# First attention layer: query squares of four heads folded in 32 lanes each and summed in one set of passes; keys normalised in place

## The chip, the cores and the metric

The kernel runs on one core of a Trainium2 chip. The metric is the device time of one launch in microseconds. The kernel before takes 1428.17 us, the median of 3 runs (1426.55 to 1432.24). A core has five engines that each run their own queue of instructions in order: PE (matrix products, with its weight loads shown as PEld), DVE, ACT and POOL (element work), and SP (here only DMA issues). They wait for each other through semaphores.

## The reference, cut to what matters

Two layers act on x, of shape 4 x 256 x 512. Each is attention to a context of 4 x 64 rows, gated and added to x, and then a feed-forward part, gated and added. Only the first layer's attention is touched by the change:

```python
q = (latents @ Wq).reshape(bsz, q_len, HEADS, HEAD_DIM)...   # 32 heads of 128
k = (kv @ Wk)...  ;  v = (kv @ Wv)...                        # 8 key heads; kv = context and latents, 320 rows
q = rms_norm(q, q_norm_w);  k = rms_norm(k, k_norm_w)        # x * rsqrt(mean(x*x) + EPS) * w
probs = softmax(q . k / sqrt(128));  out = probs @ v;  out @ Wo
```

The mean of squares of each query row (over the 128 numbers of a head) is what the change computes in another way.

## The kernel before, in words

**Groups, slots, units.** Eight groups of four heads share a key head. A group has eight slots, two for each of the four batches, and a slot handles one unit: two heads of one batch, as four score tiles of 128 rows by 320 keys (j = 0 to 3). Slots run as a software pipeline written out by hand. In a slot, PE does for different units: the scores j 0 and 1 of unit u, the transposes of the probabilities of unit u-1, the query projection of a head for half of all rows (number k = u+4), in even slots the transposes of keys, the transposes of the context's probabilities (written `transposes(v, s, [2])`), the scores j 2 and 3, the output projection of unit u-3, the values of unit u-1, at the end of odd slots the sums of squares, and the projection of keys and values. The first group's slots -1 fill the pipeline; groups 1 to 6 are a loop.

**Hi and lo.** Every operand is split into a rounded high half and the rest, and a product is three matmuls (`three`, L301 to L303). So for each PSUM bank ACT writes a high half (`qT_hi` L719, `pT_hi` L694, `oT_hi` L730) and DVE subtracts it for the low half (`qT_lo` L821, `pT_lo` L800, `pc` L805, `oT_lo` L860).

**Squares of the queries.** The transposed query of a head is a bank of 128 numbers by 512 rows. ACT squares it (`query_square`, L333) in two instructions of 64 lanes each, so that both halves of a head lie in the same 64 lanes of `sq`; the second head of a pair takes the other 64 lanes. POOL adds the two halves (`query_fold_pool`, L325). PE multiplies the sum with `pair_ones` (`query_sums`, L342), which gives the sums of two heads for 512 rows as four small matmuls (8 records in the trace). DVE turns them into a mean with epsilon (`query_var`, L350), and POOL raises it to the power -1/2 (`query_norm_pool`, L317) into `rq`. The scale `rq` enters the bias `nb` (DVE, L781) and the exponentials (ACT, L682). After the exponentials DVE takes reciprocals of the sums (`rs`, L790), and POOL multiplies the probabilities by them in two halves (`probs` L468 and, for the context's columns, `pctx` L470).

**Keys.** DVE copies raw keys to `k_raw` (L872), ACT takes sums of their squares (L745), and POOL writes the normalised keys to `k_norm` (L482, L485, L490), which PE transposes (L617 to L619).

**Weights.** SP loads pieces of 256 KB into two raw buffers; POOL and ACT split them into halves (POOL L408, L410, L432).

Of the kernel before, what the change touches and what calls it, by code (L numbers as in the profile page):

```python
# [31 lines left out]
def build(nc, x, ctx_in, mask, g_xattn, g_ffn, wq, wo, wkv, qn, kn, rw, rb, eb, fw, fb, out):  # L32
    with ExitStack() as ctx:
# [32 lines left out]
        identb = sb("identb", [P, P], BF16)  # L66
        ones = sb("ones", [P, 1])
        ones_row = sb("ones_row", [1, P])
        pair_ones = sb("pair_ones", [P, 2])
        mhalf = sb("mhalf", [P, 8])  # L70
# [27 lines left out]
        sq = sb("sq", [P, 2, 512])  # L98
        k_raw = sb("k_raw", [P, 3, HD])
# [3 lines left out]
        rq_var = sb("rq_var", [P, 4, 2])  # L103
# [7 lines left out]
        bmask = sb("bmask", [P, 2, CTX])  # L111


# [6 lines left out]
        with ExitStack() as first:  # L120
            def sb0(name, shape, dt=F32):
                return first.enter_context(nc.sbuf_tensor(name, shape, dt))
            kT = [sb0(f"kT_{n}", [P, BATCH, SEQ + CTX], F32R) for n in ("hi", "lo")]
            vx = [sb0(f"vx_{n}", [P, BATCH, 2, HD], F32R) for n in ("hi", "lo")]

            probs = sb0("probs", [P, 2, 4, SEQ + CTX])
            pT = [sb0(f"pT_{n}", [P, 2, 512], F32R) for n in ("hi", "lo")]
            pctx = sb0("pctx", [P, 2, 2, 2, CTX])
            pc = sb0("pc", [P, 512], F32R)
            oT = [sb0(f"oT_{n}", [P, 2, HPG, SEQ], F32R) for n in ("hi", "lo")]  # L130
            vc_dup = sb0("vc_dup", [P, BATCH, HD], F32R)
            vc_raw = sb0("vc_raw", [CTX, 2, HD])
# [13 lines left out]
        fwb = sb("fwb", [P, DM], BF16)  # L146
        fwm = sb("fwm", [P, 3, DM // QBLK])
# [11 lines left out]
        gate_set = sem("gate_set")  # L159
        kw_set = sem("kw_set")  # L160
# [25 lines left out]
        class Layer:  # L186
            def __init__(self, l):
# [28 lines left out]
                self.sq_sum = s("sq_sum")  # L216
                self.ssq_mm = s("ssq_mm")
# [92 lines left out]

        def query_norm_pool(pool, L, g, s):

            p = query_pair(g, s)
            if s % 2 and exists(p, PAIRS_Q):
                half, head = (s // 4 + 1) % 2, s % 4 - 1
                pool.wait_ge(L.ssq_var, p + 1)
                pool.tensor_tensor(rq[:, head:head + 2, half * 4:half * 4 + 4], rq_var[:, :, :].rearrange("p t h -> p h t"),  # L317
                                   mhalf[:, :].rearrange("p (h t) -> p h t", h=2), ALU.pow).then_inc(L.rq_ready, 1)
# [26 lines left out]
        def query_var(dve, L, g, s, src):  # L345

            p = query_pair(g, s)
            dve.wait_ge(L.ssq_mm, p + 1)
            wait(dve, L.rq_ready, p)
            dve.tensor_scalar(rq_var[:, :, :].rearrange("p t h -> p (t h)"), src, 1.0 / HD, L.eps, ALU.mult, ALU.add)\  # L350
                .then_inc(L.ssq_var, 1)
# [52 lines left out]
        def attn_pool(pool, L):  # L404
# [41 lines left out]
            def slot(g, s):  # L446
# [13 lines left out]
                if at(g, s, -1, 6) or at(g, s, 0, 0):  # L460
                    query_norm_pool(pool, L, *before(g, s))
                query_fold_pool(pool, L, g, s)
                if exists(u, UNITS):
                    for h in range(2):
                        pool.wait_ge(L.rs_ready, u * 2 + (h + 1))
# [4 lines left out]
                        pool.tensor_tensor(pctx[:, par, :, h, :], p2[:, :, 256:320], r2.to_broadcast([P, 2, CTX]), ALU.mult)\  # L470
# [6 lines left out]
                if exists(n, BATCH * GROUPS):  # L477
                    todo = [0, 1] if s % 2 == 0 else [2] if context_slot(s) else []
                    for i in todo:
# [10 lines left out]
                        pool.tensor_tensor(k_norm[:, i, :], k_raw[:, i, :], rk[:, i:i + 1].to_broadcast([P, HD]), ALU.mult)\  # L490
                            .then_inc(L.kn_ready, 1)
                if s == 1:
                    weights(g, s)
                if s == 2:
# [5 lines left out]
        def attn_pe(pe, L):  # L500
# [15 lines left out]
            def transposes(v, s, js):  # L516
# [5 lines left out]
                for j in js:  # L522
# [7 lines left out]
                    else:  # L530
                        for qt in range(2):
                            mm = pe.transpose(bank[:, qt * P:(qt + 1) * P],
                                              pctx[:, par, qt, :, :].rearrange("p h k -> p (h k)"), ident[:, :])
# [47 lines left out]
            def slot(g, s):  # L581
# [20 lines left out]
                if exists(k, UNITS):  # L602
# [3 lines left out]
                    wait(pe, L.q_lo, k - 1 if filling(g) else k)  # L606
                    if not filling(g):
                        wait(pe, L.kv_free, n * 3 + (0 if even else 1), NB * 3)
                    project_q(g, k, s)
                    if at(g, s, -1, 6) or at(g, s, 0, 0):  # L610
                        query_sums(pe, L, *before(g, s), o_bank[1])
# [22 lines left out]
                if exists(v, UNITS) and not values_last(g, s):  # L634
                    if even:
                        wait(pe, L.ssq_var, query_pair(g, s - 1) + 1, PAIRS_Q)
                    else:
# [8 lines left out]
                if not even and exists(k, UNITS) and not sums_a_slot_late(g, s):  # L646
                    wait(pe, L.o_lo, g * SLOTS + (s - 1))
                    query_sums(pe, L, g, s, o_bank[1])
                if exists(n, NB):
                    gn = g if s < 2 else g + 1  # L650
                    pe.wait_ge(L.a_conv, gn * 6 + 2)
                    if even or context_slot(s):
                        if not filling(g):
                            wait(pe, L.q_lo, k + 1, UNITS)
                        wait(pe, L.kv_free, n * 3 + (0 if even else 1))
# [4 lines left out]
                if values_last(g, s):  # L660
                    wait(pe, L.ssq_var, query_pair(g, s - 1) + 1)
# [4 lines left out]
        def attn_act(act, L):  # L666
            def slot(g, s):
# [48 lines left out]
                if exists(k, UNITS):  # L716
# [3 lines left out]
                    query_square(act, L, g, s)  # L720
# [4 lines left out]
                t_high([2])  # L725
# [37 lines left out]
        def attn_dve(dve, L):  # L763
            def slot(g, s):
# [52 lines left out]
                t_low([0, 1])  # L817
                if exists(k, UNITS):
# [5 lines left out]
                    if at(g, s, -1, 6) or at(g, s, 0, 0):  # L824
                        query_var(dve, L, *before(g, s), o_bank[1][:, 0:8])
                inverse_sum(0)
# [6 lines left out]
                t_low([2])  # L833
                if exists(u, UNITS):
                    biases([2, 3])
# [25 lines left out]
                if not even and exists(k, UNITS) and not sums_a_slot_late(g, s):  # L861
                    query_var(dve, L, g, s, o_bank[1][:, 0:8])
# [25 lines left out]
        def attn1_sp(sp, L):  # L888
# [16 lines left out]
            def slot(g, s):  # L905
# [7 lines left out]
                if at(g, s, -1, 3):  # L913
                    moe_load(sp, 1)
                for i in range(WT):
# [308 lines left out]
        def attn1_dve(dve, L):  # L1224
            misc = o_bank[1]

            def slot(g, s):
# [19 lines left out]

                if exists(u, UNITS):
# [157 lines left out]
        def context_rows(i):  # L1406

            return late_rows[:, HT * DM:(HT + 1) * DM] if i else pctx[:, :, :, :, :].rearrange("p a q h k -> p (a q h k)")
# [304 lines left out]
        def weight_columns(pe, i):  # L1713
            pe.wait_ge(w_quant, i + 1)
# [169 lines left out]
        N_CONST = 12  # L1884
# [11 lines left out]
        def constant_loads(sp):  # L1896
# [4 lines left out]
            sp.dma_start(bmask[:, :, :], mask.rearrange("a b (t p) k -> p (a b t) k", p=P)).then_inc(mask_in, 16)  # L1901
# [16 lines left out]
        def _(pool):  # L1918
# [6 lines left out]
            pool.memset(ones_row[:, :], 1.0).then_inc(const_set, 1)  # L1925
# [4 lines left out]
            pool.wait_ge(const_set, 10)  # L1930
            pool.affine_select(out=ident[:, :], in_=ident[:, :], compare_op=ALU.not_equal, fill=1.0, base=0,
                               pattern=[[-1, P]], channel_multiplier=1).then_inc(const_set, 1)
            pool.wait_ge(const_set, 11)
            pool.tensor_copy(identb[:, :], ident[:, :]).then_inc(const_set, 1)
            attn_pool(pool, layers[0])
            norm_pool(pool, 1, [1])
            attn1_pool(pool, layers[1])
# [12 lines left out]
        def _(dve):  # L1950
# [6 lines left out]
            dve.wait_ge(mask_in, 16)  # L1957
# [58 lines left out]
```

## Time and profile before

| | |
|---|---|
| median of 3 runs | 1428.17 us |
| profiled execution, its own time | 1428.51 us |
| its span, first to last instruction | 1426.7 us |
| mean granted clock of PE | 0.978 of full speed |
| busy: PE, PEld | 1338.1 us (94%), 1140.4 us (80%) |
| busy: DVE, ACT, POOL | 971.4 (68%), 858.4 (60%), 865.8 us (61%) |

Busy time is the union of an engine's instructions. PE's matmuls overlap, so their start times, not their durations, tell how fast they follow each other. The idle time before an instruction and what released it are inferred from semaphores. The first layer's attention lies between about 20 and 870 us of the span.

### The profile page before, as it was taken

The page shows a single profiled execution, that of the slowest core. Times are in us where ns is not written, and L with a number is a line of the kernel's source. Part 1 is how long each engine was busy: PE and PEld are TensorE (multiplying, and loading weights), DVE is VectorE, ACT ScalarE, POOL GpSimd, SP SyncE. Part 2 cuts the span into 40 slices and gives each one's busy share as a digit, 9 for nine tenths or more (in the row PEclk, how much of TensorE's full clock was granted, in tenths as well). Part 3 has the DMA queues.
Part 4 walks back from the last instruction along what each step waited for, and adds up shares of the span by engine and source line. Part 5 has one row for each costly group of instructions (what it writes and reads, how often), then busy time and mean ns, then how long its engine had stood idle before and what let it go on. Part 6 is the DMA issues. An engine that isn't in the chain of part 4 may idle for free.

```text
span 1426.7 us, 26111 instructions
## 1 busy us (share of the span) xinstructions
PE 1338.1 (94%) x7590; PEld 1140.4 (80%) x7592; DVE 971.4 (68%) x2406; ACT 858.4 (60%) x2246; POOL 865.8 (61%) x1059
## 2 busy tenths in 40 slices
PE   5899999999999999999999988799999999999954
PEld 4788888888888888888888866677888888888741
DVE  5456565666565656655565667579877777877898
ACT  3565566566565565665655652566777777677641
POOL 5585485575575575665764554457766767667452
PEclk9999999999999999999999999899999999999976
DMA  4010010010010010110110010111211111111001
GB/s 127 9 53 23 1 60 16 0 59 15 21 38 15 24 42 7 37 29 7 37 37 15 24 32 22 38 45 45 67 39 42 51 44 51 44 37 51 8 1 59
DMA packets 27877, 49.01 MB, mean 34 GB/s; under 512 B 4145, under 2 KB 4401, under 8 KB 27826
## 3 DMA queue, kind: packets, MB, share of 16 engines
q1 hardware_dynamic: 27826, 48.38, 11.1%
q8 instruction: 25, 0.41, 0.1%
q14 instruction: 26, 0.21, 0.0%
HBM read 46.27 MB, written 2.10 MB: 34 GB/s over the span
## 4 chain that ended last, share of the span: by engine, by line
PE 79%; DVE 11%; ACT 3%; POOL 3%; issue 2%; DMA 1%; DVEq 0%; SPq 0%; ACTq 0%; POOLq 0%
PE q_bank L301 9%; PE q_bank L303 9%; PE q_bank L302 9%; PE d_bank L301 6%; PE d_bank L303 6%; PE d_bank L302 6%; PE o_bank L301 4%; PE o_bank L303 3%; PE o_bank L302 3%; PE s_bank L1034 3%; PE t_bank L528 3%; PE s_bank L301 3%; PE s_bank L303 2%; PE s_bank L302 2%; PE o_bank L342 2%
## 5 line engine op out<-in xcount | busy, mean ns | idle before, releaser
L468 POOL TENSOR_TENSOR probs<-probs,rs 128x512 f32<-128x512 f32 x128 | 133.4, 1042 | 197.9 <-DVE rs L790 197.9
L682 ACT ACTIVATE probs<-s_bank,nb,rq 128x320 f32<-128x320 f32 x256 | 156.5, 618 | 159.3 <-DVE nb L781 159.3
L301 PE MATMUL q_bank<-xT_lo,wq_hi 128*128 128x512 f32 x480 | 196.5, 409 | 6.0 <-DVE vc_lo L879 3.9
L302 PE MATMUL q_bank<-xT_hi,wq_lo 128*128 128x512 f32 x480 | 190.6, 397 | 0.0
L303 PE MATMUL q_bank<-xT_hi,wq_hi 128*128 128x512 f32 x480 | 190.5, 397 | 0.0
L317 POOL TENSOR_TENSOR rq<-rq_var,mhalf 128x8 f32<-128x8 f32 x64 | 105.6, 1650 | 96.3 <-DVE rq_var L350 96.3
L325 POOL TENSOR_TENSOR sq<-sq 128x512 f32<-128x512 f32 x64 | 82.6, 1291 | 118.0 <-ACT sq L333 117.9
L821 DVE TENSOR_TENSOR qT_lo<-q_bank,qT_hi 128x512 fp32r<-128x512 f32 x60 | 41.5, 692 | 164.6 <-ACT sq L333 164.6
L333 ACT ACTIVATE sq<-q_bank 64x512 f32<-64x512 f32 x240 | 142.2, 593 | 9.1 <-PE t_bank L342 6.0
L301 PEld LDWEIGHTS q_bank<-xT_lo,wq_hi 128*128 128x128 f32 x480 | 90.7, 189 | 30.0 <-DVE vc_lo L879 6.1
L777 DVE TENSOR_REDUCE nmx<-s_bank 128x1 f32<-128x320 f32 x256 | 112.9, 482 | 2.0
L303 PEld LDWEIGHTS q_bank<-xT_hi,wq_hi 128*128 128x128 f32 x480 | 90.7, 189 | 21.9
L302 PEld LDWEIGHTS q_bank<-xT_hi,wq_lo 128*128 128x128 f32 x480 | 91.0, 190 | 18.8
L301 PE MATMUL d_bank<-wo_lo,oT_hi 128*128 128x512 f32 x252 | 99.9, 396 | 0.4 <-POOL wo_lo L432 0.3
L303 PE MATMUL d_bank<-wo_hi,oT_hi 128*128 128x512 f32 x252 | 99.5, 395 | 0.0
L302 PE MATMUL d_bank<-wo_hi,oT_lo 128*128 128x512 f32 x252 | 99.2, 393 | 0.0
L694 ACT CAST pT_hi<-t_bank 128x512 fp32r<-128x512 f32 x128 | 68.9, 592 | 49.3 <-PE t_bank L528 49.3
L1288 DVE TENSOR_TENSOR vw_lo<-o_bank,vw_hi 64x512 fp32r<-64x512 f32 x128 | 87.6, 685 | 3.0 <-ACT vw_hi L1190 1.3
L301 PE MATMUL s_bank<-kT_lo,qT_hi 128*128 128x320 f32 x256 | 86.4, 337 | 1.2 <-DVE qT_lo L821 1.2
L1195 ACT CAST qT_hi<-q_bank 128x512 fp32r<-128x512 f32 x60 | 35.2, 586 | 81.6 <-PE q_bank L303 81.6
L800 DVE TENSOR_TENSOR pT_lo<-t_bank,pT_hi 128x512 fp32r<-128x512 f32 x128 | 82.2, 683 | 1.0 <-ACT pT_hi L694 1.0
L1190 ACT CAST vw_hi<-o_bank 64x512 fp32r<-64x512 f32 x128 | 74.5, 582 | 8.4 <-PE o_bank L303 7.4
(349 smaller groups left out, 4209.0 us busy)
## 6 DMA issues: line engine op xcount, KB each, us to landing
raw_a<-in_wq SPq DMA_DIRECT2D x64, 256.0 KB, 2.6
raw_a<-in_wkv SPq DMA_DIRECT2D x32, 256.0 KB, 2.7
raw_o<-in_wo SPq DMA_DIRECT2D x32, 256.0 KB, 2.8
raw_o<-in_wo SPq DMA_DIRECT2D x8, 512.0 KB, 3.9
raw_a<-in_wo SPq DMA_DIRECT2D x8, 512.0 KB, 3.5
xs<-in_x SPq DMA_DIRECT2D x8, 256.0 KB, 4.9
out<-xs SPq DMA_DIRECT2D x8, 256.0 KB, 2.1
fwv<-in_fw SPq DMA_DIRECT2D x4, 256.0 KB, 2.8
```

The costliest lines, as they stand in the source:

```text
L301: pe.matmul(dst, lhs[0], rhs[1], start=start, stop=False)
L302: pe.matmul(dst, lhs[1], rhs[0], start=False, stop=False)
L303: return pe.matmul(dst, lhs[0], rhs[0], start=False, stop=stop)
L317: pool.tensor_tensor(rq[:, head:head + 2, half * 4:half * 4 + 4], rq_var[:, :, :].rearrange("p t h -> p h t"), mhalf[:, :].rearrange("p (h ...
L325: pool.tensor_tensor(sq[:, 0, :], sq[:, 0, :], sq[:, 1, :], ALU.add).then_inc(L.sq_sum, 1)
L333: ins = act.activation(sq[pos * 64:pos * 64 + 64, r, :], query_bank(g, s)[r * 64:r * 64 + 64, :], ACT.Square)
L468: pool.tensor_tensor(p2[:, :, 0:256], p2[:, :, 0:256], r2.to_broadcast([P, 2, 256]), ALU.mult)\
L682: act.activation(probs[:, par, j, 0:320], s_bank[j % 2][:, 0:320], ACT.Exp, bias=nb[:, par, j:j + 1], scale=rq[:, head, tile:tile + 1], ac ...
L777: dve.tensor_reduce(nmx[:, par, j:j + 1], s_bank[j % 2][:, 0:320], AX.X, ALU.max, negate=True)\
L800: dve.tensor_tensor(pT[1][:, j, :], bank[:, :], pT[0][:, j, :].bitcast(F32), ALU.subtract)\
L1190: ins = act.copy(hi, o_bank[0][rows, :])
L1288: ins = dve.tensor_tensor(lo, o_bank[0][rows, :], hi.bitcast(F32), ALU.subtract)
```

## The change

Four heads, instead of two, share one fold. Each head is squared in four instructions of 32 lanes and lies in its own 32 lanes of `sq`, which has four rows of 512 now. POOL adds 128x1024 and then 128x512. One pass of four small matmuls with `four_ones` gives the sums of four heads, in slots 3 and 7 (the very first two heads, in the filling slots, are summed alone). The powers stay two instructions of two heads each. On ACT the copies of the context's transposes come ahead of the squares. On DVE the reciprocals of the first half, the low half of the context's transposes and the second biases come ahead of the query's low half. Keys are copied to `k_norm` and scaled there. `pctx` has one buffer instead of two. To make room, the mask's tile, the bf16 identity and two tiles of the last layer lie over `sq`, so the mask is loaded and the bf16 identity made after the last fold of the first layer.

```diff
-        sq = sb("sq", [P, 2, 512])
-        k_raw = sb("k_raw", [P, 3, HD])
+        with ExitStack() as over_sq:
...
+            k_raw = sbs("k_raw", [P, 2, HD])
+            bmask = sbs("bmask", [P, 2, CTX])
+            identb = sbs("identb", [P, P], BF16)
...
+        sq = sb("sq", [P, 4, 512])
...
-            pctx = sb0("pctx", [P, 2, 2, 2, CTX])
+            pctx = sb0("pctx", [P, 2, 2, CTX])
...
+        def ends_four(g, s):
+            return s % 4 == 3 and not at(g, s, -1, 3) and exists(g * SLOTS + s + 4, UNITS)
...
+        def four_fold_pool(pool, L, g, s):
+            n = 1 if first_heads(g, s) else four_count(g, s)
+            lanes = slice(0, 64) if first_heads(g, s) else slice(64, P) if at(g, s, -1, 7) else slice(0, P)
+            pool.wait_ge(L.sq_done, g * SLOTS + s + 5)
...
+            pool.tensor_tensor(sq[lanes, 0:2, :], sq[lanes, 0:2, :], sq[lanes, 2:4, :], ALU.add).then_inc(L.sq_step, 1)
+            pool.wait_ge(L.sq_step, n)
+            pool.tensor_tensor(sq[lanes, 0, :], sq[lanes, 0, :], sq[lanes, 1, :], ALU.add).then_inc(L.sq_sum, 1)
...
+        def four_square(act, L, g, s):
+            pos = s % 4
...
+            for r in range(4):
+                ins = act.activation(sq[pos * 32:pos * 32 + 32, r, :], query_bank(g, s)[r * 32:r * 32 + 32, :], ACT.Square)
+            ins.then_inc(L.sq_done, 1)
+        def four_sums(pe, L, g, s, dst):
...
+            pe.wait_ge(L.sq_sum, n)
+            wait(pe, L.ssq_var, n - 1)
+            for i in range(4):
+                mm = pe.matmul(dst[:, 4 * i:4 * i + heads], sq[0:lanes, 0, i * P:(i + 1) * P],
+                               four_ones[0:lanes, 0:heads], start=True, stop=True)
...
                     for h in range(2):
+                        if h and ends_four(g, s):
+                            four_fold_pool(pool, L, g, s)
                         pool.wait_ge(L.rs_ready, u * 2 + (h + 1))
...
+                        if h == 0:
+                            wait(pool, L.t_mm, u * KT)
+                        pool.tensor_tensor(pctx[:, :, h, :], p2[:, :, 256:320], r2.to_broadcast([P, 2, CTX]), ALU.mult)\
                             .then_inc(L.pc_ready, 1)
-                if not sums_a_slot_late(g, s):
-                    query_norm_pool(pool, L, g, s)
+                if ends_four(g, s) and not sums_a_slot_late(g, s):
+                    four_norm_pool(pool, L, g, s, [0])
...
-                if not even and exists(k, UNITS) and not sums_a_slot_late(g, s):
+                if ends_four(g, s) and not sums_a_slot_late(g, s):
                     wait(pe, L.o_lo, g * SLOTS + (s - 1))
-                    query_sums(pe, L, g, s, o_bank[1])
+                    four_sums(pe, L, g, s, o_bank[1])
...
-                    query_square(act, L, g, s)
+                t_high([2])
+                if exists(k, UNITS):
+                    four_square(act, L, g, s)
...
-                t_high([2])
                 exps([2, 3])
...
-                            wait(dve, L.kn_ready, key_tile(g, s, i) - last_key_tile(s, i) + 1)
-                            dve.tensor_copy(k_raw[:, i, :], src[:, 0:HD])
+                            wait(dve, L.kt_mm, n)
+                            dve.tensor_copy(k_norm[:, i, :], src[:, 0:HD])
```

How the order moves, in slot 7 of group 0. POOL before the change (`probs` and `pctx` are the scaling by reciprocals, `sq` the fold, `rq` the powers):

```order
L325 TENSOR_TENSOR sq<-sq 128x512 [waits L0_sq_done]
L468 TENSOR_TENSOR probs<-probs,rs 128x2x256 [waits L0_rs_ready]
L470 TENSOR_TENSOR pctx<-probs,rs 128x2x64
L468 TENSOR_TENSOR probs<-probs,rs 128x2x256 [waits L0_rs_ready]
L470 TENSOR_TENSOR pctx<-probs,rs 128x2x64
L317 TENSOR_TENSOR rq<-rq_var,mhalf 128x2x4 [waits L0_ssq_var]
```

and POOL after it:

```order
L541 TENSOR_TENSOR probs<-probs,rs 128x2x256 [waits L0_rs_ready]
L545 TENSOR_TENSOR pctx<-probs,rs 128x2x64 [waits L0_t_mm]
L336 TENSOR_TENSOR sq<-sq 128x1024 [waits L0_sq_done]
L338 TENSOR_TENSOR sq<-sq 128x512 [waits L0_sq_step]
L541 TENSOR_TENSOR probs<-probs,rs 128x2x256 [waits L0_rs_ready]
L545 TENSOR_TENSOR pctx<-probs,rs 128x2x64
L377 TENSOR_TENSOR rq<-rq_var,mhalf 128x2x4 [waits L0_ssq_var]
```

The fold has moved from ahead of both halves of the probabilities to between them, and is two instructions; in slots 1 and 5 fold and powers are gone, and a second `rq` instruction follows the keys of slots 3 and 7.

ACT before the change, in the same slot (`qT_hi` is the query copy, `pc` the context's transposes):

```order
L719 CAST qT_hi<-q_bank 128x512 [waits L0_q_mm]
L333 ACTIVATE sq<-q_bank 64x512 x2
L697 CAST pc<-t_bank 64x256 [waits L0_t_mm]
L697 CAST pc<-t_bank 64x256
L682 ACTIVATE probs,sm<-s_bank,nb,rq 128x320 [waits L0_nb_ready,L0_t_mm]
```

and ACT after it:

```order
L798 CAST qT_hi<-q_bank 128x512 [waits L0_q_mm]
L776 CAST pc<-t_bank 64x256 [waits L0_t_mm]
L776 CAST pc<-t_bank 64x256
L348 ACTIVATE sq<-q_bank 32x512 x4
L761 ACTIVATE probs,sm<-s_bank,nb,rq 128x320 [waits L0_nb_ready,L0_t_mm]
```

The squares have moved behind the two context copies, and there are four of them ahead of the second pair of exponentials.

## Rows read from the trace of the kernel before

**Rows 1.** The page: busy time and share of each engine; shares of the chain.
```profile
PE 1338.1 (94%) x7590; PEld 1140.4 (80%) x7592; DVE 971.4 (68%) x2406; ACT 858.4 (60%) x2246; POOL 865.8 (61%) x1059
PE 79%; DVE 11%; ACT 3%; POOL 3%; issue 2%; DMA 1%; DVEq 0%; SPq 0%; ACTq 0%; POOLq 0%
```
**Rows 2.** Stretches: length, busy time by engine, granted clock, DMA share, GB/s.
```profile
204.00:308.00 104.00, 103.46 (x606) 90.34 (x606) 62.71 (x155) 63.11 (x177) 64.65 (x87) 1.00 0.08 26
...
52.40:74.07 21.67, 17.98 (x109) 15.52 (x110) 10.24 (x31) 12.46 (x36) 11.02 (x19) 1.00 0.00 1
```
**Rows 3.** Groups by form: count | busy us, mean ns | idle before, releaser.
```profile
L342 PE MATMUL o_bank<-pair_ones,sq 128*128 128x2 f32 x256 | 30.5, 241 | 0.4 <-POOL sq L325 0.4
...
L697 ACT CAST pc<-t_bank 64x256 fp32r<-64x256 f32 x128 | 46.7, 365 | 2.3 <-PE t_bank L532 0.9
...
L325 POOL TENSOR_TENSOR sq<-sq 128x512 f32<-128x512 f32 x64 | 82.6, 1291 | 118.0 <-ACT sq L333 117.9
...
L1572 POOL TENSOR_TENSOR qv<-qv,qa 128x1024 f32<-128x1024 f32 x2 | 4.7, 2362 | 6.9 <-DVE qa L1567 6.9
...
L408 POOL TENSOR_TENSOR wkv_hi<-raw_a,ones 128x512 fp32r<-128x512 f32 x16 | 16.6, 1041 | 4.2 <-DMA raw_a<-in_wkv 4.2
```
**Rows 4.** Timeline of PE, slot 7 of one group: start us, us, instruction, [idle before].
```profile
345.36 0.31 PE L301 MATMUL s_bank<-kT_lo,qT_hi 128*128 128x320 f32 x1
...
355.65 0.95 PE L342 MATMUL o_bank<-pair_ones,sq 128*128 128x2 f32 x8
356.47 0.36 PE L301 MATMUL q_bank<-wkv_lo,cT_hi 128*128 128x256 f32 x1
...
357.99 0.31 PE L301 MATMUL s_bank<-kT_lo,qT_hi 128*128 128x320 f32 x1
```
**Rows 5.** Timeline of ACT, the same slot.
```profile
350.11 0.58 ACT L719 CAST qT_hi<-q_bank 128x512 fp32r<-128x512 f32 x1 [0.95 <-PE q_bank L303]
350.72 1.20 ACT L333 ACTIVATE sq<-q_bank 64x512 f32<-64x512 f32 x2
```
**Rows 6.** Timeline of POOL, the same slot.
```profile
351.99 1.29 POOL L325 TENSOR_TENSOR sq<-sq 128x512 f32<-128x512 f32 x1 [4.54 <-ACT sq L333]
353.25 1.03 POOL L468 TENSOR_TENSOR probs<-probs,rs 128x512 f32<-128x512 f32 x1
354.25 0.39 POOL L470 TENSOR_TENSOR pctx<-probs,rs 128x128 f32<-128x128 f32 x1
```
**Rows 7.** Timeline of POOL, ACT and PE, slot 3 of the group.
```profile
298.62 2.56 POOL L432 TENSOR_TENSOR wo_lo<-raw_a,wo_hi 128x512 fp32r<-128x512 f32 x2
...
299.20 1.20 ACT L333 ACTIVATE sq<-q_bank 64x512 f32<-64x512 f32 x2
...
304.11 0.95 PE L342 MATMUL o_bank<-pair_ones,sq 128*128 128x2 f32 x8
```
**Rows 8.** Timeline of PE and DVE while the pipeline fills.
```profile
42.65 1.05 PE L342 MATMUL o_bank<-pair_ones,sq 128*128 128x2 f32 x8 [0.44 <-POOL sq L325]
52.40 0.41 PE L301 MATMUL s_bank<-kT_lo,qT_hi 128*128 128x320 f32 x1 [1.19 <-DVE qT_lo L821]
59.56 0.35 PE L301 MATMUL q_bank<-wkv_lo,xT_hi 128*128 128x256 f32 x1 [0.79 <-issue]
71.34 0.47 PE L301 MATMUL o_bank<-pT_lo,vx_hi 128*128 128x512 f32 x1 [2.57 <-DVE pc L805]
...
80.68 0.69 DVE L821 TENSOR_TENSOR qT_lo<-q_bank,qT_hi 128x512 fp32r<-128x512 f32 x1 [2.77 <-ACT sq L333]
...
81.71 0.38 PE L301 MATMUL q_bank<-wkv_lo,xT_hi 128*128 128x256 f32 x1 [1.35 <-POOL wkv_lo L410]
```
**Rows 9.** Timeline of POOL and PE, from slot 5 to slot 6.
```profile
331.52 1.04 POOL L468 TENSOR_TENSOR probs<-probs,rs 128x512 f32<-128x512 f32 x1 [1.70 <-DVE rs L790]
...
332.69 1.09 PE L528 MATMUL t_bank<-ident,probs 128*128 128x128 f32 x8
```

More of the change, by code:

```diff
@@ new lines, in four_square @@
+        def four_square(act, L, g, s):
+            pos = s % 4
+            if pos == 0:
+                wait(act, L.ssq_mm, 0 if filling(g) else g * 2 + s // 4 + 2)
+            for r in range(4):
+                ins = act.activation(sq[pos * 32:pos * 32 + 32, r, :], query_bank(g, s)[r * 32:r * 32 + 32, :], ACT.Square)
+            ins.then_inc(L.sq_done, 1)
+        def four_sums(pe, L, g, s, dst):
+            n = 1 if first_heads(g, s) else four_count(g, s)
+            lanes, heads = (64, 2) if first_heads(g, s) else (P, 4)
+            pe.wait_ge(L.sq_sum, n)
[3 more added lines that the diff above has]
+                               four_ones[0:lanes, 0:heads], start=True, stop=True)
+            mm.then_inc(L.ssq_mm, 1)
@@ new lines, in four_var @@
+        def four_var(dve, L, g, s, src):
+            n = 1 if first_heads(g, s) else four_count(g, s)
+            heads = 2 if first_heads(g, s) else 4
+            dve.wait_ge(L.ssq_mm, n)
+            wait(dve, L.rq_ready, 1 if at(g, s, -1, 7) else 0 if first_heads(g, s) else (g * 2 + (s + 4) // 4) * 2)
+            dve.tensor_scalar(rq_var[:, :, 0:heads], src.rearrange("p (t h) -> p t h", h=4)[:, :, 0:heads], 1.0 / HD,
+                              L.eps, ALU.mult, ALU.add).then_inc(L.ssq_var, 1)
@@ new lines, in four_norm_pool @@
+        def four_norm_pool(pool, L, g, s, heads):
+            n = 1 if first_heads(g, s) else four_count(g, s)
+            half = 0 if filling(g) else (s // 4 + 1) % 2
+            pool.wait_ge(L.ssq_var, n)
+            for head in heads:
+                pool.tensor_tensor(rq[:, head:head + 2, half * 4:half * 4 + 4],
+                                   rq_var[:, :, head:head + 2].rearrange("p t h -> p h t"),
+                                   mhalf[:, :].rearrange("p (h t) -> p h t", h=2), ALU.pow).then_inc(L.rq_ready, 1)
@@ L606, in slot @@
                     wait(pe, L.q_lo, k - 1 if filling(g) else k)
+                    wait(pe, L.sq_done, k - 1 if filling(g) else k)
                     if not filling(g):
@@ L634, in slot @@
                 if exists(v, UNITS) and not values_last(g, s):
-                    if even:
-                        wait(pe, L.ssq_var, query_pair(g, s - 1) + 1, PAIRS_Q)
-                    else:
+                    if s % 4 == 0:
+                        wait(pe, L.ssq_var, four_count(g, s - 1), FOURS_Q + 1)
+                    if not even:
                         wait(pe, L.kt_lo, n, NB)
@@ L654, in slot @@
                             wait(pe, L.q_lo, k + 1, UNITS)
+                            wait(pe, L.sq_done, k + 1, UNITS)
                         wait(pe, L.kv_free, n * 3 + (0 if even else 1))
@@ L817, in slot @@
                 t_low([0, 1])
+                inverse_sum(0)
+                t_low([2])
+                if exists(u, UNITS):
+                    biases([2, 3])
                 if exists(k, UNITS):
@@ L860, in slot @@
                     dve.tensor_tensor(lo, o_bank[sv % 2][:, :], hi.bitcast(F32), ALU.subtract).then_inc(L.o_lo, 1)
-                if not even and exists(k, UNITS) and not sums_a_slot_late(g, s):
-                    query_var(dve, L, g, s, o_bank[1][:, 0:8])
+                if ends_four(g, s) and not sums_a_slot_late(g, s):
+                    four_var(dve, L, g, s, o_bank[1][:, 0:16])
                 if exists(n, NB):
```

73 lines of the change are left out of this document (45 added, 28 removed).

## Prediction

> **What bounds the kernel now.** I read the page first, then the stretches, then one engine after another within a slot. PE is busy 94% of the span and holds 79% of the chain that ended last [rows 1]. In the first layer's steady part it is fuller still: 103.46 of 104 us, at a granted clock of 1.00 [rows 2]. There a matmul removed is time gained, and a wait that reaches PE is time lost; DVE, ACT and POOL are busy for some 60% of it and have slack, so only the lateness of what PE waits for counts. The group of the 8 records of the square sums tells how near that lateness is: in all 32 passes PE lost 0.4 us waiting for POOL's fold [rows 3].
>
> So the place to look at is a slot that ends with such a pass. I take slot 7 of one group. PE starts its scores at 345.36, reaches the sums at 355.65, goes on with the context's projection at 356.47 and with the next slot at 357.99 [rows 4]. ACT copies the query's high half at 350.11 and squares at 350.72 [rows 5]. POOL folds at 351.99 for 1.29 and is done at 353.28, 2.4 us before PE comes [rows 6].
>
> **The change, part by part.**
>
> *Fewer passes.* A pass takes PE from 355.65 to 356.47, 0.82 us [rows 4]. Of 32 passes 17 stay; 14 go in the slots 1 and 5 from group 0's slot 5 to group 7's slot 1, and one in group 0's slot 1, counted with the start below. 14 x 0.82 = 11.5 us off PE. Four result columns instead of two I cost at nothing: the eight records are the same weight loads.
>
> *Squares.* Each head takes four instructions of 32 lanes instead of two of 64. Two take 1.20 us together [rows 5]. No row has 32 lanes. From above: 128 lanes cost no more than 64 (the copy of 128x512 at 350.11 takes 0.58, half of the two squares 0.60), so lanes seem free and four take 2.41. From below: half of that, 1.20, if lanes counted. I take 2.41, as both rows of 512 columns agree. Also, the two copies of the context's transposes (2 x 0.365 [rows 3], 0.75 with their gap) now stand ahead of the squares.
>
> By the Trainium skill (ScalarE: Activation LUTs, What ACT_TABLE_LOAD costs), an activation costs a fixed part plus 0.833 ns for each element of a lane, whatever the lanes; that would be 612 ns for each, 2.45 us for four. No run here shows 32 lanes; the rule leaves no room for the lower bound, and by it the sum below would be half a microsecond higher at most.
>
> *Fold.* One add of 128x512 (1.29 us) every two heads becomes 128x1024 and then 128x512 every four. The nearest row for the first is POOL's 128x1024 add of two full inputs, 2.36 us [rows 3]; the bounds are 1.29 (if length did not count) and 2.59 (twice the row).
>
> *When the fold is ready (slot 7).* Query copy done at 350.70; context copies to 351.46; four squares to 353.87; POOL starts 0.07 later, as it does now, at 353.94, having done the first half of the probabilities long before, since the reciprocal for them no longer waits behind the query's low half. First add to 356.30, second to 357.59, with a hand-over of about 0.07 between them and another to PE: 357.73. PE still comes at 355.65. It waits 2.1 us, and a pass that was waited for takes 1.05 instead of 0.95 (42.65 [rows 8]): 2.2 us.
>
> *Slot 3* has more on POOL: the weight conversion ends at 301.18 and squares, by the same steps from 299.20, at 302.36; POOL still owes half the probabilities (1.03 and 0.39 as in [rows 6]) and starts the fold at 302.6. It ends at 306.3, PE comes at 304.11 [rows 7]: 2.3 us. Slot 7 and slot 3 together: 2.25 on average. There are 15 such passes (slots 3 and 7 of groups 0 to 6, slot 3 of group 7): 33.8 us lost. Bounds: with all four short prices above nothing is lost; with the long add and the same squares 2.5 each.
>
> *Behind that wait.* On PE the context's projection and the next slot stand behind it, and everything moves with them. On POOL the second half of the probabilities stands behind the fold: done about 1.1 us after it, while PE needs them only after the pass, the projection (1.52) and the scores (0.88), 3.3 us after it. The powers for four heads come next (two of the old size), before the next slot's biases. No second wait.
>
> *The start.* There PE already waits, and each wait I name gets later [rows 8]. At 42.65 it waits for the first fold: two more squares (1.2) and a fold longer by 2.45 make it 3.7 later. At 52.40 it waits for the fourth head's low half, behind two more squares: +1.2. At 59.56 the same for the fifth: +1.2. At 71.34 it waits for the context's low half, which now passes the squares: -1.3. The exponentials of that slot come behind four squares, and the next transposes of probabilities wait for them: +1.3. At 81.71 the row names POOL's conversion, but the query's low half had ended only 0.34 before (80.68 + 0.69); four squares and two copies later it is the last: +1.8. With the pass saved in slot 1 (-0.8): 7.1 us. Bounds 2 (the first wait alone, the rest absorbed) and 9.
>
> *Cost nothing.* Copying keys straight into the buffer: the same copies, and its new wait is for transposes that PE did a slot part earlier. One buffer for the context's probabilities: POOL's wait is for transposes at about 349.9, before it comes. More constants on POOL: it idles 4.2 us for the first weights [rows 3]. The bf16 identity made later, the mask's load moved to the layer change: neither is awaited near there; if they were, a POOL row (1.29) bounds them.
>
> **Sum.** Profiled execution 1428.5 (span 1426.7 and 1.8 around it; 0.3 above the median of the runs): +7.1 +33.8 -11.5 = 1457.9; against the median 1457.5. Slower by 2%.
>
> **Rivals.**
> - *The fold is in time: faster.* Place: the sums of slots 3 and 7. It decides at 355.65: the fold must end 2.1 us sooner than worked out. The bounds allow it only if both the squares and the long add take their low price. For it speaks that before the change POOL had 2.4 us to spare. Then -11.5 and +2 at the start: 1419.
> - *Cheap squares.* If 32 lanes cost half, the wait is 1.05 each: 15.8 lost, and about 1.5 at the start: 1434, no change to be seen. The equal rows for 64 and 128 lanes speak against it.
> - *The saved passes are not kept.* In slots 1 and 5 POOL's probabilities end at 332.56 and PE's transposes start at 332.69 [rows 9]: this chain is already as late as PE. By the steps of slot 7 the second pair of exponentials, no longer behind a late bias, ends about as much sooner as PE comes sooner (0.82), a tie; if the tie is lost, all 11.5 stay: 1469.
> - *The clock falls in the new waits.* With idle gaps of 1.19, 0.79 and 2.57 the stretch at the start kept 1.00 [rows 2, 8], which speaks against it. If the context's projection behind each wait ran at 1.2 instead of 2.4 GHz, 15 x 1.5 = 23 more: 1480. The Trainium skill (TensorE: Matmul & The Clock Gate, HAM oscillation — how this bites in real kernels) warns that waits in each round of a loop can throttle the array anew each time; the trace does not show that at these gaps.
>
> **How the numbers follow.** Forecast 0.71, saved passes lost 0.10, clock 0.03, cheap squares 0.05, fold in time 0.11. Half a per cent (7.1 us) is about what this kernel's measurement can tell from no change. Slower by more: 0.71 + 0.10 + 0.03 = 0.84; within: 0.05 and 0.02 of the fold in time (some passes late) = 0.07; faster 0.09. The range goes from 1443 (a wait of 1.4 each, 5 at the start) to 1469 (saved passes lost); outside it lie 0.19.
>
> **What would show it.** Right: an idle time of PE of about 2.2 us, 15 times, released by POOL's 128x512 add, ahead of the sums; group rounds longer by 2 x 2.25 - 2 x 0.82 = 2.9 us; ACT's 32-lane squares at 0.59; POOL's long add at 2.36; slots 1 and 5 at about 10.3 us. Wrong: sums without idle time ahead of them, or squares near 0.3; a PEclk below 9 in the slices of the first layer; idle time ahead of the transposes of probabilities.

## The result, and the profile after

The changed kernel is slower by 6%, three times what was forecast: 1519.18 us (median of 4 runs, 1510.19 to 1519.96) against 1430.2 us of the kernel before in the same comparison; ratio 1.0605, 95% interval 1.0582 to 1.0629. The forecast was 1457.5, with a range from 1443 to 1469. The profiled execution took 1518.62 us (span 1516.8, mean clock 0.945), 90.1 more than the one before.

First the stretches: the first group, groups 1 to 7, and all behind the last unit's first scores, cut at the same products of PE in both kernels. Columns: stretch, length, busy time of PE, PEld, DVE, ACT, POOL (instructions), granted clock, DMA share, GB/s. The kernel before:

```profile
52.40:151.91 99.51, 93.70 (x550) 80.94 (x551) 57.14 (x147) 59.52 (x163) 64.42 (x88) 1.00 0.09 27
151.91:847.33 695.42, 687.47 (x3966) 596.41 (x3965) 424.36 (x1043) 419.93 (x1152) 421.14 (x564) 1.00 0.08 26
847.33:1426.70 579.37, 522.69 (x2879) 433.18 (x2879) 463.03 (x1158) 358.79 (x876) 349.77 (x353) 0.95 0.13 40
```

The kernel after:

```profile
59.48:177.85 118.37, 102.59 (x534) 88.29 (x535) 61.47 (x145) 69.11 (x179) 68.32 (x88) 0.90 0.08 23
177.85:930.42 752.57, 701.45 (x3862) 606.91 (x3861) 440.08 (x1030) 487.04 (x1256) 438.36 (x565) 0.97 0.08 24
930.42:1516.80 586.38, 532.48 (x2879) 441.20 (x2879) 463.50 (x1158) 359.05 (x876) 349.98 (x354) 0.93 0.13 40
```

Read each row twice. Length less PE's busy time is idle time: 51.1 us in groups 1 to 7, where there were 8.0. And PE is busy for 14.0 us more with 104 products fewer, at a clock of 0.97: without its 13 passes (13 x 0.82 = 10.7) it should be 10.7 less busy, so its products have become longer by 24.7. A clock lower by 0.03 over 752.57 us gives away some 22.6, so the clock's loss has the size of this lengthening.

The waits view of PE in the first layer says what the idle time is (engine, what it was to write, its line, what it waited for: us in total, times, longest). After:

```profile
PE o_bank L358 <- POOL sq L338: 29.2, 13, 4.0
PE q_bank L305 <- DVE vc_lo L959: 24.9, 18, 2.1
...
PE o_bank L358 <- DVE oT_lo L940: 6.1, 3, 2.3
...
PE t_bank L605 <- POOL probs L541: 1.0, 2, 0.6
```

The same view of before has one line that matters now:

```profile
PE q_bank L301 <- DVE vc_lo L879: 3.9, 14, 0.4
```

The first and third lines of after are the 16 waits for the fold (three of them are put down to `oT_lo`, but in each POOL's second add ended last, 0.1 us or less before the sums). The second was not in the forecast at all: the query projection of slots 2 and 6 waits for `vc_lo`, the low half of the context's values.

**The wait for the fold (slot 7 of a group).** Timeline of after: start us, us, engine, line, instruction, [idle before <-releaser].

```profile
279.94 2.39 ACT L348 ACTIVATE sq<-q_bank 32x512 f32<-32x512 f32 x4
...
282.40 2.39 POOL L336 TENSOR_TENSOR sq<-sq 128x1024 f32<-128x1024 f32 x1 [2.89 <-ACT sq L348]
...
284.87 1.26 POOL L338 TENSOR_TENSOR sq<-sq 128x512 f32<-128x512 f32 x1
...
286.19 1.06 PE L358 MATMUL o_bank<-four_ones,sq 128*128 128x4 f32 x8 [1.78 <-POOL sq L338]
...
287.85 0.41 PE L306 MATMUL q_bank<-wkv_hi,cT_lo 128*128 128x256 f32 x1
```

This is the chain of the forecast: four squares in 2.39, the adds in 2.39 and 1.26, and PE late by 1.78. Slot 3 of the next group waits 2.40. But the projection behind it, which took 1.52 us from 356.47 to 357.99 [rows 4], runs at 0.21 us a product.

**The clock.** Stretches of after from the start of slot 7 to the sums, from the sums to the next slot, and the same for the next slot 3:

```profile
273.94:286.19 12.25, 10.46 (x56) 8.63 (x55) 6.93 (x17) 8.28 (x21) 6.82 (x10) 1.00 0.00 1
286.19:289.56 3.37, 3.37 (x21) 3.37 (x21) 0.17 (x1) 0.00 (x0) 2.95 (x3) 0.68 0.00 0
...
342.48:346.91 4.43, 4.43 (x20) 4.43 (x21) 0.17 (x1) 0.00 (x0) 2.95 (x3) 0.50 0.00 0
```

Behind the wait the granted clock is 0.68 and 0.50: part of the time, or all of it, at the lower of the two levels (1.2 instead of 2.4 GHz). Sums and projection take 3.37 and 4.43 us where they took 2.34 (355.65 to 357.99 [rows 4]). In the 4 us behind each of the 15 waits for the fold it was below 1.00 twelve times (0.50 to 0.77); behind the twelve waits of 1.67 us for `vc_lo`, read next, never. Behind the first group's two longer waits for `vc_lo` (2.12 and 1.82 us), which no sums follow, it was 0.50 and 0.63.

**The wait for `vc_lo` (slot 5 into 6).** Before, then after:

```profile
229.46 0.45 DVE L878 CAST vc_dup<-vc_dup 64x128 fp32r<-64x128 f32 x1
...
229.80 1.65 POOL L317 TENSOR_TENSOR rq<-rq_var,mhalf 128x8 f32<-128x8 f32 x1
229.93 0.28 DVE L879 TENSOR_TENSOR vc_lo<-vc_raw,vc_dup 64x128 fp32r<-64x128 f32 x1
...
230.46 0.48 PE L301 MATMUL q_bank<-xT_lo,wq_hi 128*128 128x512 f32 x1
...
231.41 1.04 POOL L408 TENSOR_TENSOR wq_hi<-raw_a,ones 128x512 fp32r<-128x512 f32 x1
```

```profile
259.53 1.04 POOL L478 TENSOR_TENSOR wq_hi<-raw_a,ones 128x512 fp32r<-128x512 f32 x1
260.01 0.64 DVE L958 CAST vc_dup<-vc_dup 64x128 fp32r<-64x128 f32 x1
...
260.65 1.26 POOL L480 TENSOR_TENSOR wq_lo<-raw_a,wq_hi 128x512 fp32r<-128x512 f32 x1
260.67 1.39 DVE L959 TENSOR_TENSOR vc_lo<-vc_raw,vc_dup 64x128 fp32r<-64x128 f32 x1
...
262.11 0.51 PE L305 MATMUL q_bank<-xT_lo,wq_hi 128*128 128x512 f32 x1 [1.67 <-DVE vc_lo L959]
```

Two things met in the second of them. PE comes 0.82 us sooner, as the pass of the sums is gone. And POOL, which has no power (L317, 1.65 us) to do here any more, goes straight on to the weight conversion, whose second instruction falls on DVE's subtraction. That takes 1.39 instead of 0.28 us then: it ends 0.15 us behind the conversion. Which of the two makes the wait, the first experiment tells.

The 90.1 us, each part from the rows above (the row of other waits is what is left of the idle time):

| part | forecast | measured |
|---|---|---|
| waits for the fold, 15 passes | +33.8 | +31.2 (35.3 in the view, less 4.04 of the first fold) |
| passes removed (15 x 0.82) | -12.3 (11.5, and 0.8 at the start) | -12.3 |
| first fold at the start | +3.7 | +3.6 (4.04 against 0.44 [rows 8]) |
| other waits of the first layer | +4.2 | +1.3 |
| waits for `vc_lo` | 0 | +21.0 (24.9 - 3.9) |
| longer products, first layer | 0 | +38.3 (24.7; 10.5 in the first group; 3.1 ahead of it) |
| behind the last unit's first scores | 0 | +7.0 |

In the first group too the clock's loss has the size of the lengthening (0.10 of 118.37 us is 11.8); that the 3.1 us ahead of it are the clock's isn't shown.

### The profile page after: what moved, and what is told of

Same layout as the page of the kernel before. It is cut to its first block, busy times and chain, and to the rows that moved or that the text cites. A ratio compares the mean times of both kernels' runs of the same rounds, so it can differ in the third digit from the quotient of the medians.

```text
span 1516.8 us, 26081 instructions
## 1 busy us (share of the span) xinstructions
PE 1373.8 (91%) x7470; PEld 1168.9 (77%) x7472; DVE 996.1 (66%) x2391; ACT 940.0 (62%) x2374; POOL 889.3 (59%) x1065
## 3 DMA queue, kind: packets, MB, share of 16 engines
q1 hardware_dynamic: 27826, 48.38, 10.3%
## 4 chain that ended last, share of the span: by engine, by line
PE 54%; POOL 15%; issue 15%; DVE 11%; ACT 3%; DMA 1%; POOLq 0%; SPq 0%; DVEq 0%; ACTq 0%
PE q_bank L305 7%; PE q_bank L307 6%; PE q_bank L306 6%; PE d_bank L307 4%; PE d_bank L305 4%; PE d_bank L306 4%; POOL probs L541 3%; PE s_bank L1116 3%; PE o_bank L305 3%; PE o_bank L306 2%; PE o_bank L307 2%; POOL sq L336 2%; PE s_bank L305 1%; PE t_bank L412 1%; PE s_bank L306 1%
## 5 line engine op out<-in xcount | busy, mean ns | idle before, releaser
L305 PE MATMUL q_bank<-xT_lo,wq_hi 128*128 128x512 f32 x480 | 198.0, 413 | 26.9 <-DVE vc_lo L959 24.9
L348 ACT ACTIVATE sq<-q_bank 32x512 f32<-32x512 f32 x240 | 141.3, 589 | 4.2 <-PE o_bank L358 0.6
L885 DVE TENSOR_TENSOR pc<-t_bank,pc 64x256 fp32r<-64x256 f32 x128 | 54.1, 423 | 112.9 <-ACT pc L776 112.1
L387 POOL TENSOR_TENSOR rq<-rq_var,mhalf 128x8 f32<-128x8 f32 x32 | 52.6, 1645 | 87.3 <-DVE rq_var L420 87.3
L940 DVE TENSOR_TENSOR oT_lo<-o_bank,oT_hi 128x512 fp32r<-128x512 f32 x64 | 44.2, 691 | 70.5 <-ACT oT_hi L810 70.5
L306 PE MATMUL s_bank<-kT_hi,qT_lo 128*128 128x320 f32 x256 | 82.6, 322 | 0.0
```

Of the source, the lines that this page charges most:

```text
L305: pe.matmul(dst, lhs[0], rhs[1], start=start, stop=False)
L306: pe.matmul(dst, lhs[1], rhs[0], start=False, stop=False)
L348: ins = act.activation(sq[pos * 32:pos * 32 + 32, r, :], query_bank(g, s)[r * 32:r * 32 + 32, :], ACT.Square)
L885: ins = dve.tensor_tensor(pc[CTX:P, cols_h], bank[h * CTX:(h + 1) * CTX, 0:SEQ], pc[0:CTX, cols_h].bitcast(F32), ALU.subtract)
```

## The experiments

Times are medians; ratios are against the kernel before on the same chip, whose medians were 1431 to 1432. What holds up each step was taken away in turn.

**POOL kept away from DVE.** One wait ahead of the weights of slots 1 and 6:

```diff
             def weights(g, s):
+                if not filling(g) and exists(g + 1, GROUPS) and s in (1, 6):
+                    pool.wait_ge(L.kv_free, (g * BATCH + (3 if s == 1 else 5)) * 3 + 3)
```

> The changed kernel, but POOL starts the weight conversion of slots 2 and 6 (and at the end of slot 1) only after DVE has written the low half of the context's values. Theory (a POOL conversion that runs at the same time holds up DVE's subtraction of two tiles in SBUF): that subtraction falls from 1.39 us to its 0.28 of before, the copy ahead of it from 0.64 to 0.45, and PE's idle time ahead of the query projection in slots 2 and 6 from 1.67 to about 0.4 us; 15 x 1.3 = 19 us, so about 1499. Rival (the chain behind the context's output is late only because the pass of sums that covered it is gone; POOL has no part in it): idle stays at 1.67 and the time at 1518 or a little above, as the conversions end later.

Measured: 1492.01 us, ratio 1.0414 (1.038 to 1.0449), 27 us faster than the changed kernel, 8 more than expected. Of the 25.4 us between the two profiled executions 17.9 lie in groups 1 to 7; 4.0 lie behind the last unit's first scores, where the edit changes nothing. Slots 2 and 6 take 13.95 instead of 15.47 us. Groups by form, steady part (count | busy us, mean ns | idle before), of after and of this kernel (in after, 12 of the 26 are the long ones):

```profile
L959 DVE TENSOR_TENSOR vc_lo<-vc_raw,vc_dup 64x128 fp32r<-64x128 f32 x26 | 20.6, 793 | 0.3
```

```profile
L961 DVE TENSOR_TENSOR vc_lo<-vc_raw,vc_dup 64x128 fp32r<-64x128 f32 x26 | 7.4, 283 | 0.3
```

And the timeline from slot 5 to 6 of this kernel:

```profile
255.83 0.28 DVE L961 TENSOR_TENSOR vc_lo<-vc_raw,vc_dup 64x128 fp32r<-64x128 f32 x1
...
256.17 0.50 PE L305 MATMUL q_bank<-xT_lo,wq_hi 128*128 128x512 f32 x1
256.19 1.04 POOL L478 TENSOR_TENSOR wq_hi<-raw_a,ones 128x512 fp32r<-128x512 f32 x1 [1.02 <-DVE vc_lo L961]
```

POOL's overlap is the cause. Without it the missing pass costs little: PE's idle time ahead of the projection is under 0.2 us, not 0.4, and slots 2 and 6 take some 0.2 us more than before the change (13.95 against 13.7 us).

**Useless work for POOL.** A power whose result nobody reads, where the old one stood:

```diff
+                if s in (1, 5) and not filling(g):
+                    pool.tensor_tensor(rq_spare[:, :].rearrange("p (h t) -> p h t", h=2),
+                                       ones[:, :].unsqueeze(2).to_broadcast([P, 2, 4]),
+                                       mhalf[:, :].rearrange("p (h t) -> p h t", h=2), ALU.pow)
```

> The changed kernel with one more, useless power of 128x8 on POOL in slots 1 and 5, where the kernel before had its power of two heads; its result is not used. Theory (the removed power kept POOL's conversion away from DVE): more work on POOL, 15 x 1.65 us, and the kernel is about as much faster as with the held conversion, idle of 0.4 instead of 1.67 in slots 2 and 6, about 1499. Rival (latency only): no change, 1518. Second rival (POOL's load counts): slower, up to 1518 + 25.

Measured: 1483.45 us, ratio 1.0355 (1.0322 to 1.0388): 26 us more work on POOL, and 36 us less time. The timeline from slot 5 to 6 shows both why the old power was a shelter and that a power itself does not hold DVE up:

```profile
253.01 1.65 POOL L551 TENSOR_TENSOR rq_spare<-ones,mhalf 128x8 f32<-128x8 f32 x1
253.43 0.22 DVE L963 CAST vc_dup<-vc_dup 64x128 fp32r<-64x128 f32 x1
253.66 0.28 DVE L964 TENSOR_TENSOR vc_lo<-vc_raw,vc_dup 64x128 fp32r<-64x128 f32 x1
...
254.63 1.03 POOL L479 TENSOR_TENSOR wq_hi<-raw_a,ones 128x512 fp32r<-128x512 f32 x1
```

That it beats the held conversion by 8 us is not idle time (32.4 and 32.9 us in groups 1 to 7) but products that took 5.7 us less there (696.12 against 701.81); the clock is 0.97 in both, and why, no run settled.

**The long add left out.** Only two of the four rows of squares are summed, so the results are not the layer's; the times show what the wait costs.

```diff
-            pool.tensor_tensor(sq[lanes, 0:2, :], sq[lanes, 0:2, :], sq[lanes, 2:4, :], ALU.add).then_inc(L.sq_step, 1)
-            pool.wait_ge(L.sq_step, n)
```

> The changed kernel with the long add of the fold (128x1024) left out, so that only two of the four rows of squares enter the sums. The fold ends 2.5 us sooner in slots 3 and 7. Theory (the wait for the fold costs its own length and, behind it, the clock): the 31 us of idle time ahead of the sums go, and the granted clock of groups 1 to 7 comes back from 0.97 to 1.00, another 25 us or so; with 2 to 4 us at the start about 1460. Rival (the clock falls for another reason, the waits in slots 2 and 6 or the heavier ACT): only 31 to 35 us, about 1485, and the clock stays at 0.97.

Measured: 1449.95 us, ratio 1.0125 (1.0081 to 1.017); 69 us less, 10 more than expected. Stretches as above:

```profile
56.09:161.06 104.97, 95.23 (x534) 82.32 (x535) 58.84 (x145) 69.17 (x179) 60.94 (x85) 0.97 0.08 26
161.06:866.84 705.78, 679.08 (x3863) 586.08 (x3861) 439.12 (x1030) 487.28 (x1256) 408.32 (x552) 1.00 0.08 26
```

With the wait goes the lost clock of groups 1 to 7, though the waits in slots 2 and 6 are still there (1.7 us, at 1.00): the rival falls.

**PE kept busy in the wait.**

```diff
                     wait(pe, L.o_lo, g * SLOTS + (s - 1))
+                    for _ in range(7):
+                        pe.matmul(o_bank[1][:, :], xT[0][:, 0, 0:P], xT[0][:, 0, 0:512], start=True, stop=True)
                     four_sums(pe, L, g, s, o_bank[1])
```

> The changed kernel with seven useless products of 128x512 on PE ahead of each set of sums in slots 3 and 7, some 1.6 us of work in the place of the wait; the sums overwrite them. Theory (it is the idle time that makes the clock fall): idle ahead of the sums falls from 1.8 and 2.4 us to about 0.2 and 0.8, the sums come no later, and the projection behind them keeps 0.12 us a product instead of 0.21: the clock of groups 1 to 7 at 1.00, and 15 to 27 us faster, about 1497. Rival (the clock falls for the small products of the sums themselves or for the load): clock still 0.97, time 1518 or more.

Measured: 1493.25 us, ratio 1.0419 (1.0384 to 1.0454): 26 us less with 105 products more. The fold and the sums come when they came:

```profile
278.18 1.79 PE L727 MATMUL o_bank<-xT_hi 128*128 128x512 f32 x7
278.82 1.29 POOL L338 TENSOR_TENSOR sq<-sq 128x512 f32<-128x512 f32 x1
280.17 1.05 PE L358 MATMUL o_bank<-four_ones,sq 128*128 128x4 f32 x8 [0.20 <-POOL sq L338]
...
172.85:907.53 734.68, 702.11 (x3954) 602.61 (x3952) 439.63 (x1030) 487.21 (x1256) 438.77 (x565) 1.00 0.08 25
```

The last row is the stretch of groups 1 to 7: a clock of 1.00. So it is PE's idleness ahead of the sums, and not the sums alone or the load, behind which the clock fell; its price here is about the 24.7 us of the table. Why it fell behind waits of 1.78 us with sums behind them, and not behind those of 1.67 us without, no run settled.

**The new order alone.** The kernel before, squares and folds by pairs, with ACT's and DVE's order of the change (DVE's part):

```diff
+                inverse_sum(0)
+                t_low([2])
+                if exists(u, UNITS):
+                    biases([2, 3])
                 if exists(k, UNITS):
...
-                inverse_sum(0)
...
-                t_low([2])
-                if exists(u, UNITS):
-                    biases([2, 3])
```

> The kernel before with the new order of ACT and DVE alone: copies of the context's transposes ahead of the squares, and reciprocals, low half of the context's transposes and second biases ahead of the query's low half. Squares, folds, sums and powers stay by pairs. Theory (the loss is all from the four-head fold and from the power that POOL no longer has in slots 1 and 5): within 0.5% of 1428, as the fold of two heads ends about 0.75 us later and had 2.4 us to spare. Rival (the order itself costs): slower by more than 7 us.

Measured: 1429.26 us, ratio 0.9984 (0.9971 to 0.9996). Rounds of 102.9 instead of 103.1 us; the first group takes 103.7 instead of 99.5. The order is not the loss.

**Each wait taken away another way, and both together.** First the wait for `vc_lo`. The context's values early: ACT's copy ahead of the query copy, DVE's pair (`values_low`) ahead of the low half of the output (DVE's part).

```diff
+                if not even and not context_slot(s) and exists(n, NB):
+                    values_low(n)
                 if exists(v, UNITS):
                     sv = (s - 1) % SLOTS
                     dve.wait_ge(L.o_hi, v + 1)
```

> The changed kernel, but the copy and the low half of the context's values stand earlier in slots 1 and 5: on ACT ahead of the query copy, on DVE ahead of the low half of the context's output. Theory: PE's idle time in slots 2 and 6 (1.67 us, 15 times) goes whole, nothing else moves: some 25 to 28 us, about 1491, with the waits for the fold as they were. Rival (another of DVE's products is next on that chain, 0.4 us later): half of it, about 1505.

Measured: 1478.11 us, ratio 1.0329 (1.0291 to 1.0367), 41 us less, 13 more than expected: the wait for `vc_lo` is gone (0.4 us in groups 1 to 7), slots 2 and 6 take 13.57, and the clock rose to 0.98 as well, with the waits for the fold as they were; why, no run settled.

Then the wait for the fold. The sums behind the projection:

```diff
-                    four_sums(pe, L, g, s, o_bank[1])
                 if exists(n, NB):
...
+                if ends_four(g, s) and not sums_a_slot_late(g, s):
+                    wait(pe, L.o_lo, g * SLOTS + (s - 1))
+                    four_sums(pe, L, g, s, o_bank[1])
                 if values_last(g, s):
```

> The changed kernel with the sums of slots 3 and 7 behind the projection of the context instead of ahead of it. Theory (the wait is only lateness, and the clock follows the wait): PE does 1.52 us of work first, the idle time falls from 1.8 and 2.4 to about 0.3 and 0.9 us, 15 x 1.5 = 23 us, and the clock of the steady part comes back to 0.99 or more, another 20 to 25: about 1472. Rival (the powers come 1.5 us later and the next slot's biases, exponentials and transposes wait for them): gains of less than 20, about 1500.

Measured: 1469.05 us, ratio 1.0268 (1.0244 to 1.0292), as the theory had it: 10.5 us of idle time for 27.1 in groups 1 to 7, clock 1.00. The powers a slot part later cost nothing that shows.

Early values and no long add together (again two rows of squares are left out):

> The changed kernel without the long add (only two of four rows of squares enter the sums) and with the context's values early in slots 1 and 5: both waits taken away together. Theory (fold, values' low half and the clock behind the waits are all of the loss): rounds of about 101.5 us at a clock of 1.00, less than the 103.1 of before by about the two saved passes; with some 5 us more at the start about 1424. Rival (a third loss hides behind these two): rounds of 103 us or more, 1437 or above.

Measured: 1423.87 us, ratio 0.9957 (0.9942 to 0.9972); rounds of 101.3 us. The 103.1 of before less two passes of 0.82 is 101.5, so the account of the steady part closes: no third loss of any size is hidden there.

**A version that keeps what was saved.** Values early, sums behind the projection, the fold as a chain of adds that follow the squares, and ACT's last two output weights ahead of slot 3's exponentials:

```diff
-            pool.tensor_tensor(sq[lanes, 0:2, :], sq[lanes, 0:2, :], sq[lanes, 2:4, :], ALU.add).then_inc(L.sq_step, 1)
-            pool.wait_ge(L.sq_step, n)
-            pool.tensor_tensor(sq[lanes, 0, :], sq[lanes, 0, :], sq[lanes, 1, :], ALU.add).then_inc(L.sq_sum, 1)
+            for r in range(1, 4):
...
+                pool.tensor_tensor(sq[lanes, 0, :], sq[lanes, 0, :], sq[lanes, r, :], ALU.add)\
+                    .then_inc(L.sq_sum if r == 3 else L.sq_step, 1)
```

> The changed kernel with four edits: the context's values early (as above), the sums behind the projection (as above), the fold as three adds of 128x512, each started when its square is there, and ACT's high halves of the last two output weights ahead of the first exponentials of slot 3, so that POOL converts them sooner. Theory (with the fold in time and POOL out of DVE's way the saved passes are kept): rounds of 101.5 to 102 us, 1.2 to 1.6 less than before the change, clock 1.00; with 4 to 6 us more at the start about 1424, just under the kernel before. Rival (powers late behind the moved sums): 1440 or more.

Measured: 1426.46 us, ratio 0.9961 (0.9947 to 0.9976). Rounds of 100.95 us, 2.15 less than before; the start gives most of it back (the first scores come 6.6 us later than before the change, and the first group takes 6.0 more). So, besides, pairs of 64 lanes while the pipeline fills:

```diff
+            if filling(g):
+                if s == 6:
+                    act.wait_ge(L.ssq_mm, 1)
+                for r in range(2):
+                    ins = act.activation(sq[s % 2 * 64:s % 2 * 64 + 64, r, :], query_bank(g, s)[r * 64:r * 64 + 64, :], ACT.Square)
+                ins.then_inc(L.sq_done, 1)
+                return
```

> The kernel with the four edits (values early, sums behind the projection, fold in three adds, output weights early), and while the pipeline fills the four heads squared, folded and summed by pairs of 64 lanes as before the change. Theory (the longer waits at the start, and the fallen clock behind them, come from the two extra squares of each head and the longer first folds): the first scores start at about 53 us instead of 59, the first group takes 101 to 102 instead of 105.5 us, rounds stay at 100.95: about 1417, 0.8 to 1.0% faster than the kernel before. Rival (the new order of ACT and DVE makes the waits at the start): first scores at 56 or later, 1422 to 1426.

Measured: 1421.38 us, ratio 0.9939 (0.9917 to 0.9961): faster than the kernel before by 0.6%, where 0.8 to 1.0 was expected. Its stretches, and the line of its waits for the fold (two more waits ahead of the sums, 1.3 and 1.4 us, are put down to others):

```profile
52.89:155.44 102.55, 93.51 (x534) 80.75 (x535) 61.19 (x144) 69.48 (x183) 65.18 (x88) 0.98 0.09 27
155.44:836.03 680.59, 671.51 (x3862) 586.43 (x3862) 451.93 (x1031) 484.26 (x1253) 441.96 (x579) 1.00 0.08 27
```

```profile
PE o_bank L383 <- POOL sq L350: 4.4, 6, 0.7
```

The first scores start at 52.89, as before the change [rows 8]; the first group stays 3 us longer than before, where the new order alone cost it 4. Groups 1 to 7 win 14.8 us (680.59 against 695.42), and the part behind the last unit's first scores loses 3.8.

## Why the prediction was wrong

- **Squares and fold: right.** 32 lanes take 0.59 us (2.39 for four), the long add 2.39; the bounds were 0.30 and 1.29. The waits were put at 2.1 and 2.3 us and measured 1.78 and 2.40, 31.2 us in all.
- **Fewer passes: counted right, their cover missed.** The slots 1 and 5 do take 10.3 us. But what PE does after the pass was not asked of slots 2 and 6. The line `vc_lo L879: 3.9, 14, 0.4` of before says that this chain ended about level with PE already, so any delay of it shows. The missing pass alone costs a slot some 0.2 us, as the held conversion shows; the rest is POOL's. The rival that the saved passes are lost named another wait, the transposes of probabilities (1.0 us measured in all, [rows 9]); the loss came right behind them, at the query projection, and was nearly twice the saving (21.0 against 11.5 us).
- **The step that failed first is POOL's list.** It followed what the change adds to POOL, and not what moves into the place of the powers that are taken out of slots 1 and 5: the weight conversions moved up by about 1.6 us, onto DVE's subtraction of two tiles in SBUF. That cost, 21.0 us, was not in the sum at any price.
- **The clock was given 0.03.** This is the second step that failed, and the dearer one (24.7 us of longer products in groups 1 to 7, 10.5 in the first group). The argument was a start with single idle times of 1.19, 0.79 and 2.57 us in which the clock had stayed at 1.00 [rows 2, 8]. Waits of 1.78 and 2.40, each followed by the sums, made it fall 12 times in 15. The price named, 23 us for 15 projections, is near to what groups 1 to 7 paid (24.7), in part by luck: it fell less often, and took in the sums as well (0.50 from 342.48 to 346.91). The forecast took the sum of the waits as the whole of their cost, and forecast rounds longer by 2.9 us; most were 8.6 to 10.5 longer (111.7 to 113.6 against 103.1).
- **The start: waits right, clock missed.** In the order of [rows 8], worked out and measured: 4.1 and 4.04, 2.39 and 2.39, 1.99 and 2.00, 1.27 and 1.20, 3.15 and 3.30 us; the transposes of probabilities 1.3 and 0.6. But the first group ran at 0.90 instead of 1.00 behind them (10.5 us), and held two waits for `vc_lo` and two for the fold besides. Four rows of after:

```profile
45.77 1.86 PE L358 MATMUL o_bank<-four_ones,sq 64*128 64x2 f32 x8 [4.04 <-POOL sq L338]
59.48 0.42 PE L305 MATMUL s_bank<-kT_lo,qT_hi 128*128 128x320 f32 x1 [2.39 <-DVE qT_lo L905]
62.76 0.76 PE L305 MATMUL q_bank<-xT_lo,wq_hi 128*128 128x512 f32 x1 [2.12 <-DVE vc_lo L959]
...
96.68 0.55 PE L305 MATMUL q_bank<-wkv_lo,xT_hi 128*128 128x256 f32 x1 [3.30 <-DVE qT_lo L905]
```

- **Open:** the 7.0 us behind the last unit's first scores, where nothing but the place of the mask's load and of the identity was changed. PE is busy for 9.8 us more there with as many products and idle for 2.8 less, at a clock of 0.93 instead of 0.95, so it is no new wait. The stretch takes between 579.8 and 586.4 us in the runs above, without a run that tells why.

## What to carry to other kernels

When an instruction is taken from an engine with slack, look at what moves into its place: here a removed power let a conversion run over another engine's operands. Before matmuls are removed on a full PE, list the waits of a few tenths of a microsecond that PE already has: each is a chain that ends about level with it, and whatever delays that chain (here by 1.11 us) turns into a wait. And a new wait of PE can cost more than its length where it comes back in every round: here the products behind it ran at half the clock, which cost about 24.7 us beside 27.1 of waiting in groups 1 to 7.

## What the hardware showed

- A DVE subtraction of 64x128 with both inputs in SBUF takes 0.28 us alone and 1.39 us when a POOL conversion (128x512) starts 0.02 us ahead of it, which itself keeps its 1.26. The Trainium skill (SBUF — State Buffer, Who interferes with whom) has DVE's second SBUF input come through a port that POOL shares, so that such an instruction contends with a POOL instruction that reads SBUF, and the later one is blocked for the whole of the other. The conversions of this trace agree (the subtraction ends 0.15 us behind the conversion, 1.11 later than alone). The power does not, though it reads SBUF as well: beside its 1.65 us the subtraction took 0.28, before the change and with the useless power.
- In the waits for the fold, PE's idleness and not its load is what the clock followed: with seven useless products in each wait the granted clock of groups 1 to 7 went from 0.97 to 1.00, and the kernel became 26 us faster.
